# A mixture-of-experts layer: the second product with w2 standing, one gather for two rows, four sizes

## Chip, cores and metric

The kernel runs on one core of a Trainium2 chip. The metric is device time in microseconds (us), the median of several runs; a profiled execution of the same program gives the trace. The engines are PE (TensorE, matrix products), PEld (its weight loads), DVE (VectorE), ACT (ScalarE), POOL (GpSimd, which also issues indirect DMAs) and SP (SyncE, which issues plain DMAs).

## The reference

2048 tokens of 256 numbers. Each token is rotated by two quaternions and scaled, which comes down to one 256 x 256 matrix; a router picks one of eight experts for it; the expert is a gated two-layer network, whose result is added to the token's own row of x.

```python
r = cond_rotation(x)                                    # [2048, 256], one matrix for all tokens
top1 = argmax(softmax(r @ router_w + router_b))         # one of 8 experts
for i in range(8):
    h = r @ w1[i] + b1[i]                               # w1[i]: 256 x 2048
    a, g = split(h, 2)                                  # 1024 each
    y = (a * sigmoid(g)) @ w2[i] + b2[i]                # w2[i]: 1024 x 256
    out = out + where(top1 == i, y, 0)
return x + out
```

All inputs are float32. On the inputs that the reference draws, the router sends 308, 336, 181, 195, 258, 268, 327 and 175 tokens to experts 0 to 7.

## The kernel before

**Start.** SP loads x, then w1 of expert 0 (two DMAs of 1 MB) and half of w2. PE transposes x, computes router logits and rotated rows; ACT writes the rotated rows over x in `arena`, and SP stores them, eight DMAs of two rows a partition, into `x_rows` in DRAM (L331). Meanwhile DVE and POOL count tokens by expert and build `g_idx` and `s_idx`, row indices by expert in blocks of 128 tokens (`NSUB` = 4 blocks, 512 tokens, at most in a tile), and `ctrl`, whose words hold a size class for each expert: the number of entries of `SIZES` that the count exceeds.

**The loop.** One tile an expert, i = 0 to 7 (further tiles only if an expert has over 512 tokens). PE runs a register loop (L1152); the other engines' programs are unrolled by tile. For accuracy each float32 operand is split into a rounded part (`hi`, by ACT) and the remainder (`lo`, by DVE), and each product is three matmuls: hi x hi, hi x lo, lo x hi.

- *First product* (`first_product`, L1082): w1 stands, the tile's tokens stream, as many columns as the size says (256, 288, 320, 352, 384 or 512). Eight chunks c, for each a gate part and a value part, six matmuls apiece, into three PSUM pairs used in turn. ACT takes the sigmoid of the gate (L573), DVE multiplies (L821), ACT rounds (`u_hi`, L579), DVE takes the remainder (`u_lo`, L827). ACT and DVE work with whole blocks of 128 tokens.
- *Transposes* (`turn_held`, L1062): the next tile's gathered rows `xg` are transposed into the last PSUM pair, once `pair_free[5]` says that chunk 5 was gated.
- *Second product* (`second_product`, L1127): u stands, 128 tokens at a time, and w2's 256 columns stream; per block 24 matmuls. The result has tokens on partitions.
- At chunk 2 of the next tile DVE adds the rows (`add_rows`, L844) into `y_out`, which POOL has filled with the tokens' rows of x (`fetch`, L426) and to which DVE added b2 at chunk 6 (`add_b2`, L830). POOL then scatters `y_out` to the output (`scatter`, L444), in blocks.
- POOL's order in a tile: gather of the next tile's rotated rows, scatter of the last tile, fetch for the next, four indirect DMAs each.
- At the start of a second product ACT splits the next tile's x and rounds the next w1 in four parts (`w1_hi_part`, L520), with DVE's remainders behind it (`w1_lo_part`); w2 is rounded at chunk 2 and its remainder taken at chunk 4. SP loads the next expert's w1 when all four remainders are taken (`load_tile`, L315).
- The last tile's rows are added and scattered apart (`add_last`, `end_blocks`): blocks 1 and up while PE computes block 0, whose addition and scatter end the program.

`visit` and `landing` (L935) let PE jump through the loop's code once ahead of the loop; `keep_warm` and `keep_warm_long` issue matmuls whose result nobody uses.

Of the kernel before, what the change touches and what calls it, by code (L numbers as in the profile page):

```python
# [5 lines left out]
def adaln_moe_ffn_kernel(nc, x, cond, q_right, gate, router_w, router_b, w1, b1, w2, b2, out):  # L6
# [16 lines left out]
    P = 128  # L23
# [26 lines left out]
    LANDINGS = (0, 1, 2, 3, 5)  # L50
    CONSTS = 9
    BANK = (0, 1, 1, 0)
    PLACE = (0, 0, 1, 1)
# [7 lines left out]
    x_rows = nc.dram_tensor("x_rows", (TOK, DIM), F32, kind="Internal").ap()  # L61

    ctx = ExitStack()
    with ctx:
# [3 lines left out]
        def ps(name):  # L68
            return ctx.enter_context(nc.psum_tensor(name, [P, 512], F32))
# [12 lines left out]
        x_tok = arena[:, :].rearrange("p (n d) -> p n d", n=NB)  # L82
        x_rot = x_tok
        sig = arena[:, 0:SIG_RING * ITEM].rearrange("p (c t) -> p c t", c=SIG_RING)
        u32 = arena[:, SIG_RING * ITEM:8 * ITEM].rearrange("p (c t) -> p c t", c=8 - SIG_RING)
        x_t = sb("x_t", NB * DIM)[:, :].rearrange("p (k t) -> p k t", k=KH)
# [5 lines left out]
        xg = sb("xg", NSUB * DIM)  # L92
        work = sb("work", NB * P)
        logits_t = sb("logits_t", ITEM)
        y_out = [sb(f"y_out{b}", NSUB * DIM) for b in range(YB)]
        b1_t = sb("b1_t", P)
        b2_all = sb("b2_all", NE * DIM)
# [19 lines left out]
        def early(rows, cols):  # L117
            taken[0] += cols
            return b2_all[0:rows, taken[0] - cols:taken[0]]

        q_rows = sb("q_rows", QD, rows=13)
        b1_rows = early(P, P)
        sgn_l = early(P, 64)
# [54 lines left out]
        y_ps = [ps(f"y{h}_ps") for h in range(2)]  # L178
# [3 lines left out]
        early_ps, late_ps = y_ps  # L182
# [51 lines left out]
        x_fetched = [sem(f"x_fetched{b}") for b in range(YB)]  # L234
        b2_added = sem("b2_added")
# [9 lines left out]
        mm2_done = sem("mm2_done")  # L245
        outer_done = sem("outer_done")
        last_added = sem("last_added")
        y_done = [sem(f"y_done{h}") for h in range(2)]
# [45 lines left out]

        def wrapped(c, i):

            return i + (2 if c >= CARRIED else 1)

        @block.sync
        def _(sp):  # L300
# [4 lines left out]
            sp.dma_start(b1_rows[:, :], b1.rearrange("e (c f) -> (e c) f", f=P)).then_inc(b1_loaded, 16)  # L305

# [196 lines left out]
        def _(act):  # L503
# [25 lines left out]
            def w2_hi_part(i):  # L529
# [3 lines left out]
                if i > 0:  # L533
                    act.wait_ge(mm2_done, i)
# [664 lines left out]
```

## Time and profile before

| | us |
|---|---|
| median of 3 runs | 215.18 (214.19 to 216.4) |
| the profiled execution | 215.69 |
| its span | 213.9 |

The span is what the trace covers. Busy times of PE overlap from one matmul to the next, since a matmul starts before the last has ended; the spacing of the starts tells more than the durations. "Idle before" is the time for which an engine stood still ahead of a group, with what ended it. Times in the trace count from the span's start. A name such as `y_ps` covers all numbered buffers of that name. Where an instruction is counted in a stretch, it may reach over its edge.

### The profile page before, as it was taken

The page shows a single profiled execution, that of the slowest core. Times are in us where ns is not written, and L with a number is a line of the kernel's source. Part 1 is how long each engine was busy: PE and PEld are TensorE (multiplying, and loading weights), DVE is VectorE, ACT ScalarE, POOL GpSimd, SP SyncE. Part 2 cuts the span into 40 slices and gives each one's busy share as a digit, 9 for nine tenths or more (in the row PEclk, how much of TensorE's full clock was granted, in tenths as well). Part 3 has the DMA queues.
Part 4 walks back from the last instruction along what each step waited for, and adds up shares of the span by engine and source line. Part 5 has one row for each costly group of instructions (what it writes and reads, how often), then busy time and mean ns, then how long its engine had stood idle before and what let it go on. Part 6 is the DMA issues. An engine that isn't in the chain of part 4 may idle for free.

```text
span 213.9 us, 4367 instructions
## 1 busy us (share of the span) xinstructions
PE 201.8 (94%) x1512; PEld 190.1 (89%) x1513; DVE 158.1 (74%) x308; ACT 122.2 (57%) x206; POOL 127.6 (60%) x163
## 2 busy tenths in 40 slices
PE   7997669999999999999999999999999999999991
PEld 3777525999999999999999999899999999999991
DVE  4929925789937996498888979993998379874950
ACT  2544851485817573667584777564848275736620
POOL 6003367785601788387878878877587717820851
PEclk9999997999999999999999999999999999999998
DMA  5994745789864184938599469728745691720011
GB/s 147 379 375 156 259 144 138 254 248 326 247 208 202 50 263 82 365 110 263 83 353 254 158 204 322 248 76 249 290 144 161 213 291 53 259 40 0 25 40 37
DMA packets 17540, 41.26 MB, mean 193 GB/s; under 512 B 2920, under 2 KB 11241, under 8 KB 15338
## 3 DMA queue, kind: packets, MB, share of 16 engines
q1 hardware_dynamic: 12784, 30.48, 40.3%
q0 software_dynamic: 4512, 10.50, 19.2%
q8 instruction: 7, 0.11, 0.2%
q14 instruction: 19, 0.16, 0.2%
q10 hardware_dynamic: 218, 0.01, 0.1%
HBM read 36.78 MB, written 6.03 MB: 200 GB/s over the span
## 4 chain that ended last, share of the span: by engine, by line
PE 68%; DVE 13%; POOL 7%; issue 5%; DMA 3%; ACT 2%; DVEq 0%; ACTq 0%; POOLq 0%
PE y_ps L1121 8%; PE y_ps L1122 8%; PE y_ps L1123 8%; PE g_ps L1101 6%; PE g_ps L1106 6%; PE g_ps L1102 6%; PE a_ps L1101 6%; PE a_ps L1106 6%; PE a_ps L1102 6%; DMA xg<-x_rows,g_idx 3%; POOL out_dram L438 3%; PE y_ps L931 3%; POOL y_out L429 2%; DVE arena L821 2%; DVE work L740 2%
## 5 line engine op out<-in xcount | busy, mean ns | idle before, releaser
L438 POOL DMA_INDIRECT out_dram<-y_out,s_idx x30 | 43.9, 1465 | 42.5 <-DVE y_out L850 31.7
L573 ACT ACTIVATE arena<-g_ps,b_t 128x384 f32<-128x384 f32 (+1 forms) x64 | 34.4, 538 | 46.9 <-PE g_ps L1106 46.9
L821 DVE SCALAR_TENSOR_TENSOR arena<-a_ps,b_t,arena 128x384 f32<-128x384 f32 (+1 forms) x64 | 36.1, 564 | 29.8 <-PE a_ps L1106 26.9
L1121 PE MATMUL y_ps<-w_hi,u_hi 128*128 128x256 f32 x168 | 48.6, 289 | 0.1
L1122 PE MATMUL y_ps<-w_lo,u_hi 128*128 128x256 f32 x168 | 47.5, 283 | 0.0
L1123 PE MATMUL y_ps<-w_hi,u_lo 128*128 128x256 f32 x168 | 47.5, 283 | 0.0
L429 POOL DMA_INDIRECT y_out<-in_x_dram,g_idx x32 | 41.1, 1285 | 9.8 <-issue 9.5
L417 POOL DMA_INDIRECT xg<-x_rows,g_idx x32 | 35.2, 1101 | 14.8 <-issue 9.1
L712 DVE TENSOR_TENSOR w_lo<-w_raw,w_hi 128x1024 fp32r<-128x1024 f32 x32 | 37.3, 1222 | 5.2 <-DMA xg<-x_rows,g_idx 4.0
L579 ACT ACTIVATE u_hi<-arena 128x384 fp32r<-128x384 f32 (+1 forms) x64 | 30.7, 479 | 15.5 <-DVE arena L821 15.5
L1101 PE MATMUL g_ps<-xr_hi,w_hi 128*128 128x256 f32 (+3 forms) x128 | 36.9, 301 | 0.1
L1102 PE MATMUL g_ps<-xr_hi,w_lo 128*128 128x256 f32 (+3 forms) x128 | 36.6, 299 | 0.0
L1101 PE MATMUL a_ps<-xr_hi,w_hi 128*128 128x256 f32 (+3 forms) x128 | 36.6, 299 | 0.0
L1102 PE MATMUL a_ps<-xr_hi,w_lo 128*128 128x256 f32 (+3 forms) x128 | 36.5, 299 | 0.0
L1121 PEld LDWEIGHTS y_ps<-w_hi,u_hi 128*128 128x128 f32 x168 | 32.2, 192 | 0.8 <-DVE u_lo L827 0.5
L827 DVE TENSOR_TENSOR u_lo<-arena,u_hi 128x384 fp32r<-128x384 f32 (+1 forms) x64 | 32.0, 500 | 1.1 <-ACT u_hi L579 0.3
L1122 PEld LDWEIGHTS y_ps<-w_lo,u_hi 128*128 128x128 f32 x168 | 32.2, 192 | 0.0
L1123 PEld LDWEIGHTS y_ps<-w_hi,u_lo 128*128 128x128 f32 x168 | 32.2, 192 | 0.0
L526 ACT ACTIVATE w_hi<-w_raw 128x1024 fp32r<-128x1024 f32 x32 | 31.2, 1059 | 0.0
L1106 PE MATMUL g_ps<-xr_lo,w_hi 128*128 128x256 f32 (+3 forms) x128 | 28.1, 300 | 0.0
L1106 PE MATMUL a_ps<-xr_lo,w_hi 128*128 128x256 f32 (+3 forms) x128 | 27.9, 299 | 0.0
L1101 PEld LDWEIGHTS g_ps<-xr_hi,w_hi 128*128 128x128 f32 x128 | 24.2, 189 | 0.9 <-issue 0.7
(167 smaller groups left out, 295.7 us busy)
## 6 DMA issues: line engine op xcount, KB each, us to landing
w_raw<-in_L_ffn_w_dram SPq DMA_DIRECT2D x16, 1024.0 KB, 8.0
w_raw<-in_L_ffn_w_dram SPq DMA_DIRECT2D x16, 512.0 KB
arena<-in_x_dram SPq DMA_DIRECT2D x4, 512.0 KB, 6.0
x_rows<-arena SPq DMA_DIRECT2D x8, 256.0 KB, 2.9
b_all<-in_L_ffn_b_dram SPq DMA_DIRECT2D x1, 1024.0 KB, 4.8
xg<-x_rows,g_idx POOLq DMA_INDIRECT x32, 7.0
y_out<-in_x_dram,g_idx POOLq DMA_INDIRECT x32, 4.5
out_dram<-y_out,s_idx POOLq DMA_INDIRECT x30, 3.9
```

Of the source, the lines that this page charges most:

```text
L417: nc.gpsimd.indirect_dma_start(out=xg[:, s * DIM:(s + 1) * DIM], out_offset=None, in_=x_rows, in_offset=bass.IndirectOffsetOnAxis(ap=g_idx ...
L429: nc.gpsimd.indirect_dma_start(out=y_out[i % YB][:, s * DIM:(s + 1) * DIM], out_offset=None, in_=x_flat, in_offset=bass.IndirectOffsetOnAx ...
L438: nc.gpsimd.indirect_dma_start(out=out_flat, out_offset=bass.IndirectOffsetOnAxis(ap=s_idx[:, i * NSUB + s:i * NSUB + s + 1], axis=0), in_ ...
L573: nc.scalar.activation(sig[:, c % SIG_RING, 0:n], pair[c % RING][1][:, 0:n], ACT.Sigmoid, bias=b1_t[:, bass.ds(e * (2 * NC) + (NC + c), 1) ...
L712: V.tensor_tensor(unit_of(w1_lo, u), raw_unit(u), unit_of(w1_hi[:, :].bitcast(F32), u), ALU.subtract)\
L821: V.scalar_tensor_tensor(u32[:, c % (8 - SIG_RING), 0:n], pair[c % RING][0][:, 0:n], b1_t[:, bass.ds(e * (2 * NC) + c, 1)], sig[:, c % SIG ...
L1101: T.matmul(dst, w_part(w1_hi, k), xh, start=(k == 0), stop=False)
L1102: T.matmul(dst, w_part(w1_lo, k), xh, start=False, stop=False)
L1106: last = T.matmul(dst, w_part(w1_hi, k), xr_lo[:, k * ITEM:k * ITEM + n], start=False, stop=(k == KH - 1))
L1121: T.matmul(dst, u_hi[:, uv], w2_hi[:, wv], start=first, stop=False)
L1122: T.matmul(dst, u_hi[:, uv], w2_lo[:, wv], start=False, stop=False)
L1123: last = T.matmul(dst, u_lo[:, uv], w2_hi[:, wv], start=False, stop=final)
```

## The change

- w2 stands in the second product and the tokens stream, as in the first, so its result has tokens along the columns. It is computed in two halves of 128 output columns; ACT adds b2 to each half (`biased`) and PE transposes it back (`turn_back`) during chunk 2 of the next tile, ahead of DVE's addition.
- `x_rows` has rows of 512 numbers, rotated row and row of x side by side; one gather brings both, into three buffers `pairs`, and DVE adds the result into the second half, from which POOL scatters. Fetches, the broadcast of b2 and `add_b2` go.
- Sizes are 224, 272, 336 and 512, on PE for both products; ACT and DVE work with 224, 336 or 512 columns (`WIDTH`).
- SP stores x itself into `x_rows` ahead of the rotated rows; both halves of the first w2 are loaded behind them.
- POOL gathers the rows of tile i+1 when those of tile i and the scatter of tile i-2 have landed.

```diff
-    SIZES = (256, 288, 320, 352, 384, 512)
+    SIZES = (224, 272, 336, 512)
+    WIDTH = {blocks: max(size for size, b in zip(SIZES, BLOCKS) if b == blocks) for blocks in BLOCKS}
+    TURNED = 3
...
-    x_rows = nc.dram_tensor("x_rows", (TOK, DIM), F32, kind="Internal").ap()
+    x_rows = nc.dram_tensor("x_rows", (TOK, 2 * DIM), F32, kind="Internal").ap()
...
-            load_w2(0, 0)
+            for g in range(4):
+                sp.wait_ge(x_loaded[g], 16)
+                sp.dma_start(x_rows_v[:, 4 * g:4 * g + 4, DIM:ROW], x_tok[:, 4 * g:4 * g + 4, :]).then_inc(x_part_written, 16)
             for b in range(NB // 2):
                 sp.wait_ge(x_rot_done, b + 1)
-                sp.dma_start(x_rows_v[:, 2 * b:2 * b + 2, :], x_rot[:, 2 * b:2 * b + 2, :]).then_inc(x_rows_written, 16)
-            load_w2(0, 1)
-            for s in range(NSUB):
-                sp.wait_ge(gathered[s], 16)
-            sp.dma_start(b2_all[:, :], b2.rearrange("e d -> (e d)").partition_broadcast(P)).then_inc(b2_loaded, 16)
+                sp.dma_start(x_rows_v[:, 2 * b:2 * b + 2, 0:DIM], x_rot[:, 2 * b:2 * b + 2, :]).then_inc(x_rows_written, 16)
+            for h in range(W2U):
+                load_w2(0, h)
...
             for i in range(NE):
+                wait_gathered(i)
                 if i + 1 < NE:
-                    pool.wait_ge(xg_turned, (i + 1) * KH)
-                    wait_gathered(i)
+                    if i + 1 >= YB:
+                        wait_scattered(i + 1 - YB)
                     gather(i + 1)
...
-                if i + 1 < NE:
-                    if i + 1 >= YB:
-                        wait_scattered(i + 1 - YB)
-                    fetch(i + 1)
             def end_blocks(blocks):
-                pool.wait_ge(last_added, 1)
-                for s in range(1, min(blocks, 3)):
-                    scatter_block(NE - 1, s)
-                pool.wait_ge(last_added, 2)
-                scatter_block(NE - 1, 0)
...
+                for s in range(blocks):
+                    pool.wait_ge(last_added, s + 1)
                     scatter_block(NE - 1, s)
...
+            FIRST = WIDTH[NSUB - 1]
+            def biased(i, e, h, first, cols, done=None):
+                act.wait_ge(half_done[h], i + 1)
+                put = nc.scalar.activation(yt[:, h * ITEM + first:h * ITEM + cols], y_half[h][:, first:cols], ACT.Identity,
+                                           bias=b2_t[:, bass.ds(e * KH + h, 1)])
+                if done is not None:
+                    put.then_inc(done, 1)
...
             def gate_tile(i, e, n):
                 split_x(i, n)
                 if 0 < i < NE:
                     for u in range(W1U):
                         w1_hi_part(i, u)
+                        if u % 2 == 1:
+                            biased(i - 1, i - 1, u // 2, 0, FIRST, yt_done[u // 2])
...
+                if i >= NE - 1:
+                    for h in range(KH):
+                        biased(i, e, h, 0, FIRST, yt_done[h])
...
             def add_rows(i):
-                dve.wait_ge(mm2_done, i + 1)
-                dve.wait_ge(b2_added, i + 1)
-                for h in range(2):
-                    half = bank_rows(i, h)
-                    V.tensor_tensor(half, y_ps[h][:, :].rearrange("p (s d) -> p s d", s=2), half, ALU.add)\
-                        .then_inc(y_done[h], 1)
+                for s in range(NSUB):
+                    dve.wait_ge(gathered[s], (i + 1) * 16)
+                dve.wait_ge(y_turned, i + 1)
+                rows, y = rows_of(i, 0, NSUB)
+                V.tensor_tensor(rows, y, rows, ALU.add).then_inc(y_done, 1)
...
-                    if c == 6:
-                        add_b2(i, e, blocks)
...
+            def turn_back(subs):
+                for h in range(KH):
+                    for s in subs:
+                        last = T.transpose(y_half[h][:, s * P:(s + 1) * P], yt[:, h * ITEM + s * P:h * ITEM + (s + 1) * P],
+                                           ident[:, :])
+                return last
+            def turn_back_rows(at1, blocks):
+                for h in range(KH):
+                    pe.wait_ge(yt_done[h], at1)
+                turn_back(range(blocks)).then_inc(y_turned, 1)
...
                 for c in range(NC):
+                    if c == 2:
+                        with pe.If(((i - 1) & 15) < NE - 1):
+                            turn_back_rows(at1, TURNED)
...
+            def second_product(size, at1):
+                n = SIZES[size]
                 pe.wait_ge(w2_split, at1)
-                for h in range(2):
-                    pe.wait_ge(y_done[h], at1)
-                with pe.If(f_size(word) >= BLOCKS.index(4)):
-                    row_blocks((3,), at1)
-                with pe.If(f_size(word) >= BLOCKS.index(3)):
-                    row_blocks((2,), at1)
-                row_blocks((1,), at1, done=outer_done)
-                row_blocks((0,), at1, done=mm2_done)
+                pe.wait_ge(y_done, at1)
+                for h in range(KH):
+                    dst = y_half[h][:, 0:n]
+                    for c in range(NC):
+                        if h == 0:
+                            pe.wait_ge(u_lo_done[c], at1)
+                        wv = slice(c * DIM + h * P, c * DIM + (h + 1) * P)
+                        uv = slice(c * ITEM, c * ITEM + n)
+                        T.matmul(dst, w2_hi[:, wv], u_hi[:, uv], start=(c == 0), stop=False)
+                        T.matmul(dst, w2_lo[:, wv], u_hi[:, uv], start=False, stop=False)
+                        last = T.matmul(dst, w2_hi[:, wv], u_lo[:, uv], start=False, stop=(c == NC - 1))
+                    last.then_inc(half_done[h], 1)
...
                         pe.wait_ge(pair_free[NC - RING], at1)
-                        turn_held(after, next16)
-                    second_product(word, at1)
+                        buffer = pe.snap((i + 1) - 3 * (((i + 1) * 11) >> 5), min_val=0, max_val=YB - 1)
+                        with pe.If(buffer < 1):
+                            turn_held(after, next16, 0)
+                        with pe.Else():
+                            with pe.If(buffer < 2):
+                                turn_held(after, next16, 1)
+                            with pe.Else():
+                                turn_held(after, next16, 2)
+                    by_size(word, 0, len(SIZES) - 1, lambda size: second_and_landing(size, at1))
+                    with pe.If(i >= NE - 1):
+                        turn_back_rows(next1, NSUB)
```

## Rows read from the trace of the kernel before

**Rows 1.** The page, part 1: busy time of each engine, share of the span.
```profile
PE 201.8 (94%) x1512; PEld 190.1 (89%) x1513; DVE 158.1 (74%) x308; ACT 122.2 (57%) x206; POOL 127.6 (60%) x163
```

**Rows 2.** Table by stretches: stretch, its length, busy and instructions of each engine, clock.
```profile
36.82:209.57 172.75, 172.13 (x1309) 169.73 (x1308) 135.26 (x205) 105.25 (x179) 111.93 (x87) 1.00 0.60 190
209.57:213.90 4.33, 0.00 (x0) 0.00 (x0) 0.42 (x1) 0.00 (x0) 0.98 (x1) 0.85 0.09 32
103.28:121.95 18.67, 18.36 (x152) 18.03 (x151) 16.02 (x27) 12.71 (x23) 15.32 (x12) 1.00 0.76 231
```

**Rows 3.** Groups by line and form: count, busy us, mean ns, idle before.
```profile
L1121 PE MATMUL y_ps<-w_hi,u_hi 128*128 128x256 f32 x168 | 48.6, 289 | 0.1
L1101 PE MATMUL g_ps<-xr_hi,w_hi 128*128 128x256 f32 x48 | 12.6, 283 | 0.0
L1101 PE MATMUL g_ps<-xr_hi,w_hi 128*128 128x352 f32 x32 | 10.5, 328 | 0.0
L1101 PE MATMUL g_ps<-xr_hi,w_hi 128*128 128x288 f32 x32 | 8.9, 295 | 0.1
L1057 PE MATMUL a_ps<-ident,xg 128*128 128x128 f32 x21 | 5.6, 296 | 0.3 <-DMA xg<-x_rows,g_idx 0.3
L1101 PE MATMUL g_ps<-xr_hi,w_hi 128*128 128x320 f32 x16 | 4.9, 316 | 0.0
```

**Rows 4.** PE in order of time: start us, length us, instruction.
```profile
51.24 0.27 PE L1057 MATMUL a_ps<-ident,xg 128*128 128x128 f32 x1
...
51.78 0.27 PE L1057 MATMUL g_ps<-ident,xg 128*128 128x128 f32 x1
...
61.65 0.32 PE L1101 MATMUL a_ps<-xr_hi,w_hi 128*128 128x352 f32 x1
...
62.61 0.32 PE L1101 MATMUL g_ps<-xr_hi,w_hi 128*128 128x352 f32 x1
...
86.57 0.28 PE L1101 MATMUL g_ps<-xr_hi,w_hi 128*128 128x256 f32 x1
...
87.29 0.28 PE L1101 MATMUL a_ps<-xr_hi,w_hi 128*128 128x256 f32 x1
```

**Rows 5.** Groups by line and form, ScalarE and VectorE.
```profile
L836 DVE TENSOR_TENSOR y_out<-y_out,b_all 128x768 f32<-128x768 f32 x5 | 4.8, 952 | 0.0
L541 ACT ACTIVATE logits_t<-a_ps,rb_rows 128x256 f32<-128x256 f32 x1 | 0.5, 474 | 1.0 <-PE a_ps L983 1.0
```

**Rows 6.** Weights of tile 4 in order of time, and all w1 loads' landing.
```profile
105.24 0.81 SPq L309 DMA_DIRECT2D w_raw<-in_L_ffn_w_dram  x2
...
115.88 0.39 PE L1121 MATMUL y_ps<-w_hi,u_hi 128*128 128x256 f32 x1
...
117.91 3.90 ACT L526 ACTIVATE w_hi<-w_raw 128x1024 fp32r<-128x1024 f32 x4
...
DMA to landing us min/median/max: 4.8/8.0/11.0
```

**Rows 7.** The start: page part 2 (40 slices), then waits, then order of time.
```profile
GB/s 147 379 375 156 259 144 138 254 248 326 247 208 202 50 263 82 365 110 263 83 353 254 158 204 322 248 76 249 290 144 161 213 291 53 259 40 0 25 40 37
...
POOL xg L417 <- DMA x_rows<-arena: 3.7, 1, 3.7
...
31.07 3.21 PE L931 MATMUL y_ps<-still 128*128 128x512 f32 x4 [2.13 <-issue]
...
32.17 2.36 DVE L712 TENSOR_TENSOR w_lo<-w_raw,w_hi 128x1024 fp32r<-128x1024 f32 x2 [3.99 <-DMA xg<-x_rows,g_idx]
```

**Rows 8.** The chain that ended last, its end: start us, us, what.
```profile
209.60 0.44 DVE y_out L863
210.04 0.27 issue
210.31 0.98 POOL out_dram L438
```

**Rows 9.** PE in order of time, plain fp32 matmuls of the rotation.
```profile
19.00 1.06 PE L1002 MATMUL g_ps<-b_all,x_t 128*128 128x128 f32 x8
```

More of the change, by code:

```diff
@@ L118, in early @@
             taken[0] += cols
-            return b2_all[0:rows, taken[0] - cols:taken[0]]
+            return scratch[0:rows, taken[0] - cols:taken[0]]
         q_rows = sb("q_rows", QD, rows=13)
         b1_rows = early(P, P)
+        b2_rows = early(KH * NE, P)
         sgn_l = early(P, 64)
@@ L233, in adaln_moe_ffn_kernel @@
         gathered = [sem(f"gathered{s}") for s in range(NSUB)]
[L234 to L235 removed]
+        x_part_written = sem("x_part_written")
         xg_turned = sem("xg_turned")
@@ L417, in gather @@
                     nc.gpsimd.indirect_dma_start(
-                        out=xg[:, s * DIM:(s + 1) * DIM], out_offset=None, in_=x_rows,
+                        out=pairs[buffer_of(i)][:, s * ROW:(s + 1) * ROW], out_offset=None, in_=x_rows,
                         in_offset=bass.IndirectOffsetOnAxis(ap=g_idx[:, i * NSUB + s:i * NSUB + s + 1], axis=0),
@@ L853, in add_last, with rows_of @@
-            def add_last(i, blocks):
-                dve.wait_ge(b2_added, i + 1)
-                dve.wait_ge(outer_done, i + 1)
-                rows = bank_rows(i, 1)[:, 0:min(blocks - 1, 2)]
-                V.tensor_tensor(rows, y_ps[1][:, :].rearrange("p (s d) -> p s d", s=2)[:, 0:min(blocks - 1, 2)], rows,
-                                ALU.add).then_inc(last_added, 1)
-                dve.wait_ge(mm2_done, i + 1)
-                for a in range(2 if blocks == NSUB else 1):
-                    rows = bank_rows(i, 0)[:, a]
-                    V.tensor_tensor(rows, y_ps[0][:, a * DIM:(a + 1) * DIM], rows, ALU.add).then_inc(last_added, 1)
-                dve.wait_ge(last_added, 3 if blocks == NSUB else 2)
-                for h in range(2):
-                    dve.sem_inc(y_done[h], 1)
+            def rows_of(i, first, count):
+                return (pairs[buffer_of(i)].rearrange("p (s k h d) -> p s k h d", s=NSUB, k=2, h=KH)[:, first:first + count, 1],
+                        y_ps[:, :].rearrange("p (h s d) -> p s h d", h=KH, s=NSUB)[:, first:first + count])
@@ new lines, in add_rows @@
+            def add_rows(i):
+                for s in range(NSUB):
+                    dve.wait_ge(gathered[s], (i + 1) * 16)
+                dve.wait_ge(y_turned, i + 1)
+                rows, y = rows_of(i, 0, NSUB)
+                V.tensor_tensor(rows, y, rows, ALU.add).then_inc(y_done, 1)
+            def add_last(i, blocks):
+                for s in range(blocks):
+                    dve.wait_ge(gathered[s], (i + 1) * 16)
+                dve.wait_ge(y_turned, i + 1)
+                for s in range(blocks):
+                    rows, y = rows_of(i, s, 1)
+                    V.tensor_tensor(rows[:, 0], y[:, 0], rows[:, 0], ALU.add).then_inc(last_added, 1)
+                dve.wait_ge(last_added, blocks)
+                dve.sem_inc(y_done, 1)
@@ L1024, in _ @@
             pe.wait_ge(b1_loaded, 16)
-            T.transpose(early_ps[:, 0:P], b1_rows[:, :], ident[:, :]).then_inc(b1_turned, 1)
+            pe.wait_ge(b2_loaded, 16)
+            T.transpose(early_ps[:, 0:P], b1_rows[:, :], ident[:, :])
+            T.matmul(early_ps[:, P:P + KH * NE], b2_rows[:, :], ident[0:KH * NE, 0:KH * NE], start=True, stop=True)\
+                .then_inc(b1_turned, 1)
             landing(1)
```

151 lines of the change are left out of this document (73 added, 78 removed).

## The prediction

> **What bounds the kernel now.** The page comes first: PE is busy for 94% of the span, every other engine for 57 to 74% [rows 1]. A share is an average, so the table by stretches comes next: the loop over the eight tiles runs from 36.82 to 209.57, 172.75 us, with the clock granted in full, and its tail takes 4.33 us [rows 2]. Then, by line and form, how many matmuls there are of each width [rows 3], and, in order of time, how far apart their starts lie [rows 4]. Six matmuls of 352 columns start in 0.96 us, 160.0 ns each; six of 256 in 0.72 us, 120.0 ns each; five steps between transposes of 128 columns take 0.54 us, 108 ns each. The line through the first two is 13.3 ns + 0.4167 ns a column, the upper of the two clock levels (2.4 GHz).
>
> Is the loop nothing but that? First products: 96 matmuls a tile, eight chunks times gate and value times six. By [rows 3] there are three tiles of 256 columns (48 of this form on the gate side is 16 a tile), two of 288, one of 320, two of 352, which makes 96 x (3 x 120.0 + 2 x 133.3 + 146.7 + 2 x 160.0) ns = 104.96 us. Second products: 21 blocks of 128 tokens (168 / 8), 504 matmuls of 256 columns, 60.48 us. Transposes of gathered rows within the loop: 36, 3.89 us. Sum 169.33 of 172.75; 3.42 us are gaps. So PE issues back to back, and the time goes with its count of columns. The reader should keep two things: the spacing of starts, not the busy duration (which overlaps), is the price of a matmul; and a gain on another engine pays only out of those 3.42 us.
>
> The profiled execution took 215.69 us, 1.79 more than its span, and 0.51 above the median of the three runs. I sum against 215.69 and take 0.51 off.
>
> **The change part by part.**
>
> *Sizes and second product.* The reference's router on its own inputs sends 308, 336, 181, 195, 258, 268, 327 and 175 tokens to experts 0 to 7, which agrees with the widths in [rows 3]. The new widths are then 336, 336, 224, 224, 272, 272, 336, 224. On the line, 336 columns cost 153.3 ns and 272 cost 126.7 ns; 224 would cost 106.7 ns, but a 128-column matmul already costs 108, so I take that floor. First products: 96 x (3 x 153.3 + 2 x 126.7 + 3 x 108) = 99.58 us. The second product now has 48 matmuls a tile (two halves of the output columns, eight chunks, three terms) of the tile's width, exactly half: 49.79 us instead of 60.48. The saving comes from blocks no longer rounded up to 128 tokens. Together -16.07 us.
>
> *Turning the result back.* With w2 standing, the result comes out with tokens along the columns, so it must be transposed: six transposes at chunk 2 of tiles 1 to 7, 42 x 108 ns = +4.54 us on PE, which nothing hides. The loop's issue time becomes 99.58 + 49.79 + 3.89 + 4.54 = 157.80 us, 11.53 less than 169.33.
>
> *ScalarE.* Two Identity copies a tile with the bias b2, 336 wide. The nearest is the Identity of 256 columns with a bias, 474 ns [rows 5]; by proportion at most 622; I take 0.55 us. ScalarE is busy 105.25 of the loop's 172.75 us [rows 2]; 16 x 0.55 = 8.8 more is covered while it has slack in every tile. But the place adds a wait: the copy of half 0 stands between w1 roundings 2 and 3 of the next tile and waits for PE to finish half 0; behind it are queued roundings 2 and 3, the copy of half 1, and the sigmoids; VectorE's remainders 2 and 3 wait for those. Four roundings take 3.90 us [rows 6]. In a 224 tile, from the start of the second product: two roundings are through by about 3.3 us (in tile 4 they began 2.03 us after the second product did, 117.91 against 115.88 [rows 6], of which 0.65 was the b2 addition, so 1.4, then 1.95), half 0 ends at 2.6, the copy at 3.9, the other roundings at 5.9, half 1's copy at 6.4, the last remainder at 7.1 to 7.6. PE reaches the turning at 5.18 + 2.6 = 7.8, so it doesn't wait; the first gating, ready at 6.5, starts about 1 us late. Three PSUM pairs (3 x 1.3 us) cover that. If the cover is gone, the price is that 1 us in a tile (rival 2).
>
> *VectorE.* The b2 addition goes (952 ns in each of five tiles, [rows 5], less in three), and the other instructions get narrower. The row additions become one of the same size; they wait for the transposes, which precede them on PE. In tile 3 VectorE is busy 16.02 of 18.67 us [rows 2]; with its b2 addition gone, 0.63 by proportion to the 952, and nothing taken for narrower columns, 15.4 of a 224 tile's 10.37 + 0.65 + 0.43 + 5.18 = 16.6 us. It is still second in line, not first.
>
> *GpSimd.* It is busy 111.93 us of the loop [rows 2] with four gathers, four fetches and four scatters a tile; the fetches go, and the gathers carry rows of twice the length. GpSimd isn't on PE's path except where it is late, so I count this as zero; it now gathers a tile earlier. Its new wait (the scatter of tile i-2 has landed) holds back only gathers that have most of a tile to spare.
>
> *Weights.* w1 of tile 4 was issued at 105.24 and first used at 117.91, 12.7 us later; landing takes 4.8 to 11.0 us [rows 6]. With a tile 2 us shorter 10.6 are left: enough for the median of 8.0, just short of the worst. Lateness would now stop PE at the turning too, since half 1's copy is queued behind all four roundings. Zero, with 2 us as its upper bound.
>
> *Branches.* PE now chooses one of four second products by a jump, and one of three gather buffers, after the wait for a free PSUM pair. What do jumps cost? All gaps of the loop are 3.42 us over 16 changes of phase, each with branches, so about 0.2 us. "Runtime: NRT & Kernel Launch" of the Trainium skill (section on instruction fetch mechanics) says that a taken branch to a target outside the window of two pages makes the engine wait for a DMA fetch. By that rule this part would lose a fetch at each second product; the trace of before neither has such a jump nor shows a stall at those it has. In the sum the gaps stay at 3.42 us: about 1 us less because tiles 4 and 5 lose the b2 addition ahead of their last remainder, about 1 us more for registers and branches. Bounds 1.5 and 5.5.
>
> *Start.* 2 MB of x now go to x_rows ahead of the rotated rows on SP's queue; w2's first half (0.5 MB) moves behind them, the b2 broadcast goes. GpSimd's first gather waited 3.7 us for the rotated rows [rows 7]. The first five slices (5.35 us each) moved 147, 379, 375, 156 and 259 GB/s [rows 7]; the 1.5 MB more fit in what slices four and five leave below 375, 1.8 MB. Below: nothing. Above: the whole 2 MB in series, 5.6 us. Gathers land at 32.17 (VectorE's wait for the first two), while PE is busy with warming matmuls until 34.28 [rows 7], 2.1 us of cover, so PE starts 0 to 3.5 us later. I take 0.6, near the lower end, since room is there. The larger gather (+0.35 us for 128 KB at 375 GB/s) stays in the cover.
>
> *Tail.* Before: 0.44 (addition) + 0.27 + 0.98 (one scatter) + 2.61 until the span ends at 213.90 [rows 2, 8]; blocks 1 and up had been added while PE computed block 0. Now everything waits for half 1: copy 0.55, eight transposes 0.86 + 0.16, addition 0.44, issue 0.27, scatter 0.98, second scatter 0.27 + 0.98, landing 2.61, hand-overs 0.3: 7.4. So +3.1, uncovered; bounds 2.5 and 4.
>
> Sum: 215.69 - 11.53 + 0.6 + 3.1 = 207.9; less 0.51, **207.4 us**.
>
> **The rivals.**
>
> 1. *The gaps close as well.* Removing GpSimd's fetches and the b2 additions takes the gaps to 1.5 us or below and the start stays put: 203.5 to 204.9. Against it: 224 tiles leave VectorE little room.
>
> 2. *PE is fed late.* The 1 us by which gating starts late in short tiles isn't recovered, or w1 lands late. For it: VectorE has 1.2 us to spare in 16.6. Price 0.5 to 0.75 us in each of eight tiles, 4 to 6 us: 211.4 to 213.4.
>
> 3. *The jump to the second product costs a fetch*: slower. Place: between the transposes of gathered rows and the first matmul of each second product; cover there 0.43 to 0.65 us. The dearest jump in the trace is the idle stretch of 2.13 us ahead of the warming matmuls at 31.07 [rows 7], a jump there and back with register loads. At 1.07 uncovered by about 0.5, 8 x 0.57 = 4.6, giving 212; at 2.13, 8 x 1.63 = 13, giving 220.4. It turns the sign from 0.96 us a tile. Against it: no gap at the present jumps.
>
> 4. *Narrow matmuls cost more*: slower. No matmul of w1 or w2 below 256 columns stands in the trace. Plain fp32 matmuls, two records of 128 columns each, take 1.06 us for eight records [rows 9], 265 ns for 128 columns. If 224 columns ran at that price (464 ns), 432 matmuls would add 154 us: 361. Any floor above 126 ns would already eat the gain. Against it: the line from 352 to 256 shows no bend.
>
> **How the numbers follow.** Forecast 0.58, own range 204.9 (gaps 1.5, start 0) to 210.5 (gaps 5.5, start 1.6); rival 1 0.08; rival 2 0.14; rival 3 0.13, half of it above 217; rival 4 0.07. The range runs from 203.5 to 214.5: above it most of rival 3 and rival 4, below it a remnant of rival 1, 0.2 together. One per cent, about what a measurement can tell here, is 213.0 to 217.3. Faster: 0.58 + 0.08 + 0.11 of rival 2 = 0.77. Same: 0.03 + 0.06 of rival 3 = 0.09. Slower: 0.07 + 0.07 = 0.14.
>
> **What would show it.** Starts of 224-column matmuls 107 to 109 ns apart, of 336 at 153; second products of 5.2, 6.1 and 7.4 us; six transposes in 0.65 us at chunk 2 with no idle time before them; no idle time of PE ahead of a second product over 0.5 us; loop start by 37.5; 7 to 8 us from PE's last product to the end. Wrong would be: PE idle before the turning (ScalarE or w1 late), idle ahead of second products at each tile (jumps), a start after 38.5, or an expert in the 512 size: expert 1 with 336 tokens stands exactly on its limit, and one token more there would add 144 x 73.3 ns = 10.6 us.

## The result and the profile after

The changed kernel takes 227.8 us (median of 10 runs, 224.4 to 233.1) against 214.5 us for the kernel before (213.4 to 216.4). Five of its runs are fast, 224.4 to 226.7 us, and five slow, 228.9 to 233.1; every ratio here compares fast runs alone, and the execution profiled below, 230.4 us, is a slow one. The ratio is 1.048, 95% interval 1.043 to 1.053. The forecast was 207.4 us, range 203.5 to 214.5. It is slower, and by far more than the range allowed. Sizes read from the trace belong to that one execution; what a run typically loses is told by the run times of e2 and e3, further down.

The page of the changed kernel, parts 1 to 3 (busy time; the clock in 40 slices; queues):

```profile
span 228.7 us, 4301 instructions
PE 200.5 (88%) x1444; PEld 185.8 (81%) x1445; DVE 146.1 (64%) x293; ACT 126.2 (55%) x222; POOL 85.5 (37%) x130
PEclk9967997967999999999999999999999999999996
q8 instruction: 13, 0.21, 0.4%
```

PE is busy for almost the same time as before [rows 1], in a span 15 us longer, so the added time is idle PE. The clock line has three dips in the first ten slices (slices 3 and 4, 7, 9 and 10). And the queue that brings TensorE's code carries 13 packets of 16 KB; on the page of the kernel before it carried 7:

```profile
q8 instruction: 7, 0.11, 0.2%
```

The table by stretches of the changed kernel (stretch; its length, then busy time and instructions of PE, PEld, DVE, ACT, POOL; clock; DMA share; GB/s), cut at the first product of tile 0, the first product of tile 1, and PE's last product:

```profile
0.00:47.14 47.14, 34.15 (x206) 23.06 (x208) 24.34 (x105) 17.63 (x28) 14.78 (x75) 0.89 0.70 233
47.14:76.40 29.26, 26.02 (x150) 25.12 (x151) 16.60 (x24) 14.77 (x25) 6.03 (x6) 0.88 0.52 174
76.40:221.56 145.16, 139.10 (x1080) 136.78 (x1080) 104.36 (x162) 93.26 (x169) 62.73 (x48) 1.00 0.52 180
221.56:228.70 7.14, 1.23 (x10) 0.85 (x8) 0.76 (x2) 0.54 (x1) 1.97 (x2) 0.73 0.09 30
```

The loop before ran from 36.82 to 209.57 [rows 2]. The table below sets the same cuts side by side; e2 and g1 are experiments told further down.

| stretch, us | before | forecast | after | e2 | g1 |
|---|---|---|---|---|---|
| to tile 0's first product | 36.82 | 37.4 | 47.14 | 37.80 | 37.62 |
| tile 0 | 23.79 | | 29.26 | 23.57 | 23.29 |
| tiles 1 to 7 | 148.96 | | 145.16 | 145.22 | 138.80 |
| loop (the two together) | 172.75 | 161.2 | 174.42 | 168.79 | 162.09 |
| tail | 4.33 | 7.4 | 7.14 | 7.11 | 7.09 |
| span | 213.90 | 206.0 | 228.70 | 213.70 | 206.80 |

So in this execution 10.3 us are lost ahead of the loop and some 5.7 in tile 0 (against e2), while tiles 1 to 7 gain 3.8 us, a third of the 11.5 forecast for the loop. Where PE stood still early, in order of time (start us, length us, instruction, count, idle time before it and what ended it):

```profile
9.39 0.83 PE L969 MATMUL g_ps<-ident,x_own 128*128 128x128 f32 x4
13.66 1.10 PE L969 MATMUL a_ps<-ident,x_own 128*128 128x128 f32 x4 [3.44 <-issue]
...
43.13 0.81 PE L928 MATMUL y_ps<-still 128*128 128x512 bf16 x3
47.14 0.39 PE L1129 MATMUL g_ps<-xr_hi,w_hi 128*128 128x336 f32 x1 [3.20 <-issue]
...
50.83 0.65 PE L1130 MATMUL a_ps<-xr_hi,w_lo 128*128 128x336 f32 x1 [1.06 <-issue]
...
66.35 0.27 PE L1063 MATMUL g_ps<-ident,x_turn 128*128 128x128 f32 x1
68.34 0.39 PE L1150 MATMUL y_ps<-u_hi,w_hi 128*128 128x336 f32 x1 [1.72 <-issue]
```

"issue" is idle time for which no semaphore answers. Between the fourth and the fifth group of transposes (9.39 and 13.66) the program has `visit(2)`; ahead of 47.14 PE enters tile 0's first product, ahead of 68.34 its second. Of tile 0's 5.7 us, the idle places at 50.83 and 68.34 are 2.8; the rest is longer busy time (26.02 us against 23.12 in e2) at a granted clock of 0.88 against 1.00. `visit(k)` jumps to the place in the loop's code where `landing(k)` stands (a stop, below), and straight back, early in the kernel. When the packets came is read from the DMA view of single stretches. From 0 to 39.5 us:

```profile
q8 instruction: 6, 0.10, 1.1%
```

from 39.5 to 76 us:

```profile
q8 instruction: 7, 0.11, 1.3%
```

and from 76 to 228 us, where the view has only one line of an instruction queue, and none for q8:

```profile
q14 instruction: 14, 0.11, 0.2%
```

So six packets come by 39.5 us, seven from there to the end of tile 0, and nothing later: the code, some 109 KB by the count of the next section, then stays. From tile 1 on, something else holds the gain down.

### The profile page after: what moved, and what is told of

Same layout as the page of the kernel before. It is cut to its first block, busy times and chain, and to the rows that moved or that the text cites. A ratio compares the mean times of both kernels' runs of the same rounds, so it can differ in the third digit from the quotient of the medians.

```text
span 228.7 us, 4301 instructions
## 1 busy us (share of the span) xinstructions
PE 200.5 (88%) x1444; PEld 185.8 (81%) x1445; DVE 146.1 (64%) x293; ACT 126.2 (55%) x222; POOL 85.5 (37%) x130
## 4 chain that ended last, share of the span: by engine, by line
PE 83%; issue 8%; DMA 4%; POOL 2%; DVE 1%; ACT 1%; DVEq 0%; POOLq 0%
PE g_ps L1129 8%; PE a_ps L1130 8%; PE y_ps L1150 8%; PE g_ps L1130 8%; PE g_ps L1134 8%; PE a_ps L1129 7%; PE a_ps L1134 7%; PE y_ps L1152 7%; PE y_ps L1151 7%; PE y_ps L1091 2%; PE y_ps L928 2%; DMA x_turn<-x_rows,g_idx 2%; PE a_ps L1004 2%; PE a_ps L969 2%; PE g_ps L969 1%
## 5 line engine op out<-in xcount | busy, mean ns | idle before, releaser
L840 DVE SCALAR_TENSOR_TENSOR arena<-a_ps,b_t,arena 128x336 f32<-128x336 f32 (+1 forms) x64 | 33.4, 521 | 42.7 <-PE a_ps L1134 39.1
L570 ACT ACTIVATE arena<-g_ps,b_t 128x336 f32<-128x336 f32 (+1 forms) x64 | 32.2, 503 | 45.5 <-PE g_ps L1134 45.5
L1129 PE MATMUL g_ps<-xr_hi,w_hi 128*128 128x336 f32 (+2 forms) x128 | 37.2, 306 | 7.2 <-issue 7.0
L1150 PE MATMUL y_ps<-u_hi,w_hi 128*128 128x336 f32 (+2 forms) x128 | 38.0, 297 | 1.7 <-issue 1.7
L1152 PE MATMUL y_ps<-u_lo,w_hi 128*128 128x336 f32 (+2 forms) x128 | 37.5, 293 | 0.0
L1151 PE MATMUL y_ps<-u_hi,w_lo 128*128 128x336 f32 (+2 forms) x128 | 37.5, 293 | 0.0
L1130 PE MATMUL a_ps<-xr_hi,w_lo 128*128 128x336 f32 (+2 forms) x128 | 36.2, 299 | 1.1 <-issue 1.1
L1130 PE MATMUL g_ps<-xr_hi,w_lo 128*128 128x336 f32 (+2 forms) x128 | 36.2, 298 | 0.0
L1129 PE MATMUL a_ps<-xr_hi,w_hi 128*128 128x336 f32 (+2 forms) x128 | 36.1, 298 | 0.0
L1129 PEld LDWEIGHTS g_ps<-xr_hi,w_hi 128*128 128x128 f32 x128 | 24.6, 192 | 9.1 <-issue 9.1
L846 DVE TENSOR_TENSOR u_lo<-arena,u_hi 128x336 fp32r<-128x336 f32 (+1 forms) x64 | 29.2, 456 | 1.2 <-ACT u_hi L576 0.5
L1129 PEld LDWEIGHTS a_ps<-xr_hi,w_hi 128*128 128x128 f32 x128 | 24.8, 194 | 0.0
## 6 DMA issues: line engine op xcount, KB each, us to landing
x_rows<-x_own SPq DMA_DIRECT2D x4, 512.0 KB, 10.5
```

The costliest lines, as they stand in the source:

```text
L570: nc.scalar.activation(sig[:, c % SIG_RING, 0:n], pair[c % RING][1][:, 0:n], ACT.Sigmoid, bias=b1_t[:, bass.ds(e * (2 * NC) + (NC + c), 1) ...
L840: V.scalar_tensor_tensor(u32[:, c % (8 - SIG_RING), 0:n], pair[c % RING][0][:, 0:n], b1_t[:, bass.ds(e * (2 * NC) + c, 1)], sig[:, c % SIG ...
L846: V.tensor_tensor(u_lo[:, at:at + n], u32[:, c % (8 - SIG_RING), 0:n], u_hi[:, at:at + n].bitcast(F32), ALU.subtract).then_inc(u_lo_done[c ...
L1129: T.matmul(dst, w_part(w1_hi, k), xh, start=(k == 0), stop=False)
L1130: T.matmul(dst, w_part(w1_lo, k), xh, start=False, stop=False)
L1150: T.matmul(dst, w2_hi[:, wv], u_hi[:, uv], start=(c == 0), stop=False)
```

## The experiments

Addresses below are estimates, counted from the built program at 64 bytes an instruction, two instructions for a matmul (the trace has a weight load for each, PEld x1445). The 64 bytes follow from the Trainium skill, "Runtime: NRT & Kernel Launch", section on instruction fetch mechanics: blocks of 16 KiB hold 256 instructions. The packets here have that size (13 are 0.21 MB). By this count `landing(2)` stood at 36.7 KB in the kernel before, at the end of its first size, and at 38.4 KB in the changed one: the turning back lengthens each first product.

**e1, the changed kernel again.**

> The changed kernel, unaltered. Theory A (code): the start and the first tile are long because TensorE jumps into 16 KB pieces of its code that are not there yet; then an execution whose clock is undisturbed shows the same idle places marked 'issue' (3.4 us near 10 us, 3.2 us ahead of the first product, 1 to 2 us inside tile 0 and ahead of its second product), 13 packets on the instruction queue, and 222 to 223.5 us of span. Theory B (disturbed clock): without a disturbed clock these places shrink to below 1 us and the loop starts before 40 us.

225.3 and 229.2 us; in the profiled execution (the second, span 227.4) 13 packets; idle places of 2.24 us near 10 us, 2.97 ahead of the first product, 0.83 within it, 2.35 ahead of the second product; loop start at 45.24. The pattern stands. But the span isn't the 222 to 223.5 us that were expected of an undisturbed clock, so e1 speaks for theory A without deciding. From here on theory B means the stores of x.

**e2, one stop moved.**

In `first_product`, behind each chunk, and with no `landing(2)` any more behind size 0:

```
+                    if (size, c) == (0, 5):
+                        landing(2)
...
-                if size in LANDINGS:
+                if size in LANDINGS[1:]:
```

> One edit to the changed kernel: the place in TensorE's code that its second early visit jumps to moves 3 KB ahead (from the end of the 224-column first product to behind its sixth chunk), to where the kernel before had it to within 1.4 KB. Nothing else moves. Theory A (the visit reaches one 16 KB piece too far, and pieces fetched in advance are lost by it): instruction packets go from 13 to 7 or 8, the 3.4 us idle near 10 us and the 3.2 us ahead of the first product vanish, the loop starts at 36.8 to 38 us instead of 47, tile 0 takes 15 us in its first product instead of 18.7: 208 to 213 us, ratio to the kernel before 0.97 to 0.995. Theory B (the 2 MB of stores of x delay the start) and theory C (the loop's control costs it all): within 1 us of the unaltered changed kernel, 223 to 227 us, ratio 1.04 to 1.05.

216.08 us, ratio 1.006 (1.003 to 1.010): 8 to 11 us less than the changed kernel's 224.4 to 226.7. The page of e2:

```profile
span 213.7 us, 4304 instructions
...
q8 instruction: 7, 0.11, 0.2%
```

PE of e2 in order of time, at the second visit and at the loop's start:

```profile
9.22 0.64 PE L969 MATMUL g_ps<-ident,x_own 128*128 128x128 f32 x4
9.70 0.64 PE L969 MATMUL a_ps<-ident,x_own 128*128 128x128 f32 x4
...
37.11 0.81 PE L928 MATMUL y_ps<-still 128*128 128x512 bf16 x3
37.80 0.39 PE L1129 MATMUL g_ps<-xr_hi,w_hi 128*128 128x336 f32 x1
```

Its DMA view from 0 to 39.5 us, from there to the end of tile 0, and tile 0 in the table by stretches:

```profile
q8 instruction: 6, 0.10, 1.0%
...
q8 instruction: 1, 0.02, 0.3%
...
37.80:61.37 23.57, 23.12 (x152) 22.71 (x151) 18.52 (x27) 14.97 (x26) 9.81 (x8) 1.00 0.68 224
```

Seven packets; both idle places are gone, and tile 0 takes 23.57 us. Up to 39.5 us both kernels fetch six packets; after that the changed kernel fetches seven and e2 one. As seven in all suffice, the other six bring code a second time or code that isn't used; the trace doesn't say which. Between 10.5 and 11.5 us each of the two fetches one packet: the changed kernel stands still meanwhile, e2 runs on. The expected 208 to 213 us are missed by 3, because tiles 1 to 7 are as in the changed kernel (145.22 against 145.16): that is a cause of its own.

**e3, its mirror in the kernel before.**

```
+                    if (size, c) == (1, 0):
+                        landing(2)
...
-                    if low in LANDINGS:
+                    if low in LANDINGS[1:]:
```

> The mirror of it in the kernel before: its second visit's place moves 1.7 KB further (from the end of the first product of size 256 to behind the first chunk of the next size), to the address that the changed kernel has. Nothing else moves. Theory A: instruction packets rise from 7 to 11 to 14, the loop starts 5 to 10 us later than 36.8, the time is 220 to 228 us (ratio 1.03 to 1.06). Theories B and C: 214 to 216 us (ratio 0.995 to 1.005).

224.87 us (median of five runs, 224.4 to 234.8), ratio 1.045 (1.037 to 1.053). The page of e3:

```profile
q8 instruction: 13, 0.21, 0.4%
```

PE of e3 in order of time:

```profile
13.76 0.46 PE L967 MATMUL a_ps<-ident,arena 128*128 128x128 f32 x1 [4.04 <-issue]
...
44.68 0.38 PE L1101 MATMUL g_ps<-xr_hi,w_hi 128*128 128x320 f32 x1 [3.08 <-issue]
...
62.28 0.32 PE L1057 MATMUL a_ps<-ident,xg 128*128 128x128 f32 x1 [2.81 <-issue]
...
65.21 0.57 PE L1123 MATMUL y_ps<-w_hi,u_hi 128*128 128x256 f32 x1 [2.06 <-issue]
```

A kernel with none of the change, one stop 1.7 KB further: 13 packets, idle places near 10 us, ahead of the first product and in tile 0, ten microseconds. With e2 this shows that the early loss hangs on the place of that stop.

**e4, the stores of x later.**

The loop `for g in range(4)` with its wait for `x_loaded` and its store moves as it is:

```
             x_rows_v = x_rows.rearrange("(p n) d -> p n d", p=P)
-            for g in range(4):
...
             for b in range(NB // 2):
...
+            for g in range(4):
...
             for h in range(W2U):
```

> In the changed kernel the four stores of x's own rows (2 MB) stand behind the eight stores of the rotated rows instead of ahead of them, so that nothing of them moves before about 20 us. Theory B (their traffic delays the code and the start): the idle place near 10 us shrinks from 3.4 us to below 1 us, the clock rises at about 7.7 us as before, and what the later stores cost the first gather (up to 5 us) is all that is left: 216 to 223 us. Theory A: the 3.4 us near 10 us stay as they are (3 to 3.8 us), the loop starts no sooner than in the unaltered changed kernel, 224 to 230 us.

234.76 us, ratio 1.092 (1.082 to 1.103), worse than either theory had it. PE of e4 in order of time:

```profile
14.31 0.72 PE L969 MATMUL a_ps<-ident,x_own 128*128 128x128 f32 x4 [2.65 <-issue]
...
49.91 0.48 PE L1063 MATMUL a_ps<-ident,x_turn 128*128 128x128 f32 x1 [3.69 <-DMA x_turn<-x_rows,g_idx]
```

On the point that tells them apart theory A held, though below its 3 to 3.8 us: 2.65 us near 10 us stay without the stores. The queue carried 10 packets with the stop where the changed kernel has it, so the stop alone doesn't fix their number. Beyond that, the first transposes now wait for the gather, which waits for the late stores; I had set that price too low. The stores belong where the change put them.

**g2, no visits at all.** The six `visit` and `landing` calls are taken out of the changed kernel.

> The changed kernel without any of its early visits and stops: TensorE meets each piece of its code when it first needs it. Theory A: no lost pieces, so 6 or 7 instruction packets and no idle near 10 us, but the jumps into the first product and the second product of tile 0 meet code that is not there, 3 us each with the clock falling behind them: loop start 37 to 42, 217 to 223 us, so the visits as they stand in the changed kernel (224.4 to 226.7) are worse than none. If the visits still gain something as they stand: over 227 us.

224.80 us, ratio 1.044 (1.037 to 1.052). The page of g2:

```profile
q8 instruction: 7, 0.11, 0.2%
```

PE of g2 in order of time, the entries into tile 0's first and second product:

```profile
38.72 0.62 PE L1128 MATMUL g_ps<-xr_hi,w_hi 128*128 128x336 f32 x1 [3.16 <-issue]
...
61.49 0.62 PE L1149 MATMUL y_ps<-u_hi,w_hi 128*128 128x336 f32 x1 [4.60 <-issue]
```

Seven packets, no idle near 10 us, and the fetches met in tile 0 instead. It is 2 us slower than the upper end of what I expected, and no better than the 224.4 to 226.7 us of the changed kernel. So visits in place are worth 8.7 us (224.80 against e2's 216.08), and the changed kernel's visits were worth nothing: they brought six packets more, and the stalls stayed.

**g3, how exactly.** As e2, with the stop behind chunk 6, at 36.9 KB instead of 35.4.

> As e2, but the second stop only 1.5 KB earlier than in the changed kernel instead of 3 KB (behind the seventh chunk, within 0.3 KB of its address in the kernel before). Theory A, if a border between two pieces lies between the address of before and that of after: as e2, 7 packets, 215 to 217 us. If it is the distance of the jump, smoothly: between the two, 218 to 222 us.

232.3 us, 13 packets, idle 3.17 us near 10 us: as bad as the changed kernel, and not between. It isn't smooth: 7 packets become 13 somewhere between 35.4 and 36.9 KB. That a border between two pieces lies there is how theory A reads it. By my count the kernel before stood within 0.3 KB of it, at 36.7; a few hundred bytes are less than the count can vouch for.

**f1, f2, f3: the rest of the loop.** All three start from e2. PE of e2 in order of time, at the end of tile 2's first product (ahead of L1063) and of its second (ahead of L1129):

```profile
96.11 0.39 PE L1134 MATMUL a_ps<-xr_lo,w_hi 128*128 128x224 f32 x2
97.11 0.33 PE L1063 MATMUL a_ps<-ident,x_turn 128*128 128x128 f32 x1 [0.62 <-issue]
...
102.27 0.27 PE L1153 MATMUL y_ps<-u_hi,w_lo 128*128 128x224 f32 x1
...
103.05 0.28 PE L1154 MATMUL y_ps<-u_lo,w_hi 128*128 128x224 f32 x1
104.18 0.34 PE L1129 MATMUL g_ps<-xr_hi,w_hi 128*128 128x224 f32 x1 [0.85 <-issue]
```

VectorE of e2 in order of time, before that end (L736 w2's remainders, L840 the gating of chunk 5):

```profile
93.46 2.29 DVE L736 TENSOR_TENSOR w_lo<-w_raw,w_hi 128x2048 fp32r<-128x2048 f32 x1
95.66 0.45 DVE L840 SCALAR_TENSOR_TENSOR arena<-a_ps,b_t,arena 128x224 f32<-128x224 f32 x1
```

Seven steps of 224 columns from 102.27 to 103.05 are 0.78 us, 111.4 ns each. From 103.05 to 104.18 are 1.13 us, 1.02 more than a step; from the last pair at 96.11 (two steps) to 97.11 the excess is 0.78. Counted in this way, e2 loses 5.2 us ahead of the seven first products of tiles 1 to 7 (0.62, 0.28, 1.02, 1.16, 0.91, 0.92, 0.26) and 3.3 us ahead of the transposes of the 224- and 272-column tiles (0.78, 0.89, 1.00, 0.59). The second kind: the transposes wait for `pair_free[5]`, given by the gating of chunk 5, and that stands behind w2's remainders of 2.29 us. It ends at 96.11, the transposes start 1.00 us later; the first product's last pair starts at that same 96.11. To cost nothing, the release would have to come about 1 us ahead of the first product's end.

f1 moves the load of the next tile's word off the way from one tile to the next:

```
                         turn_first(word, at16, load_next)
-                    with pe.Else():
-                        load_next()
...
                     with pe.If(i < NE - 1):
+                        load_next()
...
-                        pe.wait_ge(pair_free[NC - RING], at1)
                         buffer = pe.snap(...)
+                        pe.wait_ge(pair_free[NC - RING], at1)
...
+                    with pe.Else():
+                        load_next()
```

> e2 (the changed kernel with the second stop 3 KB earlier) and one edit in TensorE's loop: the register load of the next tile's word moves from the head of the loop to behind the first product, ahead of the wait for the pair's tile, and the register with the buffer's number is worked out ahead of that wait. Theory D (the gaps ahead of each first product, 0.26 to 1.16 us and 5.2 in all, are the sequencer's way from one tile's last matmul to the next tile's first, longer than what the queued 224- and 272-column matmuls cover): these gaps fall to below 2 us in all, 212 to 214 us. Theory E (VectorE is late in the short tiles and sets their pace): the gaps only move to the place ahead of the transposes of the next tile, 215.5 to 216.5 us as e2.

213.13 us, ratio 0.994 (0.992 to 0.997); 2.3 us of gaps stay ahead of the first products, a little over the 2 expected. f2 adds: the `If` on `size_before` with `turn_back_rest` goes from the loop's head into chunk 2 of the first product.

> f1 and a second edit: the question whether the tile before had 512 columns leaves the loop's head too and is asked inside the first product, beside the turning back. Theory D: at most 0.3 us less a tile than f1 (three register and branch instructions of some fifteen on that way), 211.5 to 213.5 us, the gaps ahead of the first products below 1.2 us in all. Theory E: as e2, 215.5 to 216.5 us.

211.21 us, ratio 0.987 (0.982 to 0.993). PE in order of time at the same place, the start of tile 3, first of f1:

```profile
103.94 0.27 PE L1154 MATMUL y_ps<-u_lo,w_hi 128*128 128x224 f32 x1
104.61 0.34 PE L1129 MATMUL g_ps<-xr_hi,w_hi 128*128 128x224 f32 x1 [0.40 <-issue]
```

then of f2:

```profile
101.06 0.28 PE L1156 MATMUL y_ps<-u_lo,w_hi 128*128 128x224 f32 x1
101.39 0.34 PE L1131 MATMUL g_ps<-xr_hi,w_hi 128*128 128x224 f32 x1
```

The excess there falls from 1.02 to 0.56 and 0.22; in all from 5.2 to 2.3 and 0.7 us. The gaps ahead of the transposes stay (3.15 us in f2): working out `buffer` ahead of the wait did nothing for them. Theory D holds for the first kind of gap, and the time follows.

f3 changes e2 on VectorE only:

```
-                    if c == 4 and i < NE:
+                    if c == 5 and i < NE:
                         w2_lo_part(i)
```

> e2 and one edit on VectorE alone: the two w2 remainders (2.3 us) stand behind the gating of chunk 5 instead of ahead of it, so that the tile that the transposes wait for comes free earlier. Theory E: the gaps ahead of the transposes in the 224- and 272-column tiles (0.6 to 0.9 us, 3.3 in all) fall to 0.2 to 0.35 each, and the second product starts as soon as they end: 213.5 to 214.8 us. If the second product then waits for the remainders instead, 215 to 217 us. Theory D alone (the gap is register work behind the wait): gaps as in e2, 215.5 to 216.5 us.

213.02 us, ratio 0.993 (0.989 to 0.996), half a microsecond better than expected. PE in order of time, the end of tile 2's first product:

```profile
96.09 0.39 PE L1134 MATMUL a_ps<-xr_lo,w_hi 128*128 128x224 f32 x2
96.32 0.27 PE L1063 MATMUL a_ps<-ident,x_turn 128*128 128x128 f32 x1
```

No excess is left ahead of the transposes in any tile, those ahead of the first products stay as in e2 (0.64, 0.28, 1.02, 1.17, 0.90, 0.96, 0.27), and one new wait of 0.37 us for the remainders appears at the second product of the last tile. Theory E holds for the second kind: both theories were right, each for its own gaps.

**f4, the sizes alone.** In the kernel before, `SIZES = (224, 272, 336, 512)`, `LANDINGS = (0, 1, 2, 3)`, no `visit(6)`.

> One part of the change alone, in the kernel before: the four sizes for the first product, with the second product in row blocks, the gathers and the loop as they were (the sixth early visit, whose place in the code is gone with two of the sizes, is left out). By the spacing of the rows the first products shorten by 4.3 us in all. If nothing else waits: 210 to 211 us. If the transposes then wait for VectorE, whose work for a tile is as long as before (theory E): 0.4 to 0.8 us in each of five tiles come back there, 212.5 to 214 us.

212.05 us, ratio 0.988 (0.984 to 0.993): 2.2 us of the 4.3, a little better than the second case. Some 0.7 us of the 2.2 lie ahead of the loop, which starts at 36.14 instead of 36.82 with one visit less. PE has excess of 0.69, 1.47, 0.62 and 0.62 us ahead of the transposes in the short tiles, two of them ended by the gather; the kernel before has 0.14, 0.41, 0.20 and 0.21 there. So the wait behind VectorE and the gather grows with the narrower sizes alone.

**g1, all of it together.** f2 and f3, with `c == (5 if i < NE - 1 else 4)`.

> f2 and f3 together (stop 2 earlier, the loop's head shortened, VectorE's w2 remainders behind chunk 5), with the remainders of the last tile left ahead of chunk 5, since f3 showed its second product waiting 0.4 us for them. If the two kinds of gap are separate causes, their gains add: f2's 211.2 less the 2.6 us that f3 took from the gaps ahead of the transposes, 208 to 209.5 us, ratio 0.970 to 0.980. If VectorE sets the pace of the short tiles (theory E), the gain of f3 is gone once TensorE is sooner at each tile: 210.5 to 211.5 us.

208.64 us against 215.10, ratio 0.969 (0.965 to 0.973). The table by stretches, cut as above:

```profile
37.62:60.91 23.29, 23.29 (x151) 22.82 (x151) 18.45 (x28) 14.55 (x25) 10.60 (x8) 1.00 0.70 227
60.91:199.71 138.80, 138.16 (x1082) 136.71 (x1080) 104.92 (x163) 93.18 (x169) 61.24 (x48) 1.00 0.54 188
199.71:206.80 7.09, 1.23 (x10) 0.86 (x8) 0.76 (x2) 0.54 (x1) 1.97 (x2) 0.73 0.09 30
```

PE is busy for 138.16 of 138.80 us in tiles 1 to 7. The gains add, and this kernel beats both: the change's computation is sound, the gain was lost in control, order and the place of code. Its span, 206.80, is 0.8 above the forecast's sum.

## Why the prediction was wrong, point by point

**Matmul prices: right but for one term.** 336 columns at 153.3 ns and 272 at 126.7 stand as forecast. 224 was put at the transposes' 108 ns and takes 111.4 to 111.7; 432 of them at 3.5 make 1.5 us.

**Start: the step that failed worst.** I costed the contention of 2 MB of stores, took 0.6 us of 0 to 3.5, and that part held: e2 starts its loop at 37.80, 1.0 later than before. What I didn't cost at all is that the diff moves the stops (`LANDINGS`, and longer first products). I treated the visits as a detail although [rows 7] show one of them with 2.13 us of idle. That price, 8 to 11 us by the run times (in the profiled execution 10.3 ahead of the loop and 5.7 in tile 0), is shown by e2 and e3 to hang on one stop, 1.5 to 3 KB.

**Branches and rival 3: right kind, wrong place and size.** I held a code fetch at every second product against no fetch anywhere, and read "no gap at the present jumps" as evidence that jumps are free. In the changed kernel they cost 3.16 and 4.60 us once without the visits (g2); that the visits made them free in the kernel before too is likely, but no run shows it. I also wrote that the trace of before has no such jump, but its loop returns to its head at each tile, with seven packets in all. After tile 0 no packet of code arrives and no second product waits for one, so a price a tile was wrong; a price once, at the start, was not among my cases. The rule of the Trainium skill ("Runtime: NRT & Kernel Launch", instruction fetch mechanics) is that a taken branch out of a window of two pages forces a fetch. Here it doesn't hold as a price of every far jump, since the loop jumps back over some 90 KB (by the count above) at each tile and no packet comes after tile 0; but that a jump to code that isn't there stops the engine agrees with the 3.16 and 4.60 us of idle in g2.

**Gaps of the loop kept at 3.42 us (bounds 1.5 to 5.5): failed.** Tiles 1 to 7 alone have some 8.4 us in e2. I averaged the gaps of before over 16 changes of phase (0.2 us each) as if that were the cost of a branch. By e2, f1 and f2 a gap is rather what is left over once the matmuls already queued have run. An estimate from e2's gaps: 0.27 behind 336-column tiles, 0.91 behind 272, 1.09 behind 224; the slope from first to last, 0.82 us for 41.8 ns a matmul, is some 20 matmuls queued, so a way of about 3.3 us, covered for 3.1 us at 153.3 ns and only for 2.2 at 111.5. The 0.62 us behind tile 0, also 336 columns wide, doesn't fit, and no run tests the count of 20. By the same count f2's way is 2.2 + 0.26 = 2.5 us, and that of the kernel before, with gaps of 0 to 0.24 us behind 20 x 120 ns, at most about 2.6. The change does both at once: more register work and branches on the way, and shorter matmuls to hide it.

**VectorE.** My check ran over the w1 remainders and the first gating (1 us late, covered), and stopped there. The wait came at the other end of the tile: chunk 5's gating stands behind w2's remainders, and a shorter first product ends before it has been free for the 1 us that the transposes need. Rival 2 had its price nearly right (0.5 to 0.75 us a tile; 0.6 to 1.0 in four tiles) at another place. f4 shows that the sizes alone lengthen this wait.

**Turning back and the copies: right.** Six transposes in 0.57 us at chunk 2, with no idle before them in the changed kernel. **Tail: right**, 7.14 us against 7.4; the copy took 0.55 and its wait 0.72 us.

**The sum.** Of the 22.7 us between the forecast span of 206.0 and 228.7: start 9.7, tile 0 about 5.7, less 0.3 in the tail; the rest of the loop is 7.5, of which gaps make 5.0 (8.4 against the 3.4 assumed) and the 224-column price 1.5, and 1.0 isn't assigned. Removing each cause by its own edit leaves 208.64 against 207.4.

What stays open: why a stop a little further on brings six packets more and these stalls (how the engine keeps pieces of code isn't in the trace, only that 13 packets come instead of 7), and what sets the length of the idle places: near 10 us the changed kernel stood for 2.24 us in one execution and 3.44 in another.

## What to carry to other kernels

When a diff changes the length of a loop's code, compare the packets of the instruction queue and the idle places marked "issue" before and after, before anything else: in these kernels one stop 1.5 to 3 KB too far cost 8 to 11 us, more than the 6.5 us that the change is worth with its losses removed (g1). A gap between phases isn't the price of its branches but what the queued work doesn't hide, so making the work ahead of it shorter lengthens the gap; take loads and questions off that way. And when an engine's stretch gets shorter, look through the whole order of the engine that feeds it, from the start of the tile to its last chunk, for what stands ahead of each release.

## What the runs showed of the hardware

- TensorE's code comes in 16 KB packets. With the stops in place 7 packets bring it, none after tile 0, and it stays over all eight tiles (e2; 109 to 113 KB by the count above, an estimate); with one stop reaching 1.5 to 3 KB further it takes 13 (the changed kernel, e3, g3).
- Code that isn't there cost 3.16 and 4.60 us of idle TensorE at two jumps (g2), although a packet takes about 1.1 us (0.4% of 16 engines over 228.7 us for 13). Where such idle places fell into tile 0, its granted clock was 0.88 (the changed kernel), against 1.00 in e2.
- On the way from one tile to the next, uncovered, a register load is worth some 0.46 us a tile (e2 to f1, with one number worked out earlier), and with the question on the tile before 0.8 to 0.9 (e2 to f2, behind 224 and 272 columns).
- Matmuls of 224 columns, each with 128x128 weights of its own, start 111.5 ns apart (e2), above the 106.7 ns that the line through wider ones gives.
